# The recurrence's n in a PSUM bank of its own, and the expert weights' spread in the banks of the up products

## The edit

The tile n_ (128x16, f32) leaves SBUF for a new PSUM bank g_N. The bank of W is given up: W[0] and W[1] are now the upper halves of U0 and U1. So the up products of a pair wait for the weightings of the pair before, each spread product has its own signal, and Gelu waits for the spread of its own bank instead of for the up products. The factors of the spread (sel16, cs) grow from 48 to 128 partitions, the added ones zero; the products with bw1 and bw2 still take 48.

```diff
-        n_, omz, zh, zn = (sb(k, [128, B]) for k in ("n", "omz", "zh", "zn"))
+        omz, zh, zn = (sb(k, [128, B]) for k in ("omz", "zh", "zn"))
...
-        sel16 = mb("sel16", [48, NP, 2, 128], F16)
+        sel16 = mb("sel16", [128, NP, 2, 128], F16)
...
-        cs = [mb(f"cs{u}", [48, TW], F16) for u in (0, 1)]
+        cs = [mb(f"cs{u}", [128, TW], F16) for u in (0, 1)]
...
-        A_, B_, W, Y = (bank("m_" + k) for k in "ABWY")
+        n_ = bank("g_N")[:, 0:B]
+        A_, B_, Y = (bank("m_" + k) for k in "ABY")
         U = [bank("m_U0"), bank("m_U1")]
+        W = [u[:, TW:2 * TW] for u in U]
...
                         if p or not (isinstance(n, int) and n == 0):
                             pe.wait_ge(on["gelu_done"], n * NE + 2 * p)
+                            pe.wait_ge(on["weighted"], n * NE + 2 * p)
...
                         last.then_inc(on["up_done"], 1)
-                        if p or not (isinstance(n, int) and n == 0):
-                            pe.wait_ge(on["weighted"], n * NE + 2 * p)
                         for a in (0, 1):
-                            last = mm(W[:, TW * a:TW * a + TW], sel16[:, p, a, :], cs[par][:])
-                        last.then_inc(on["spread"], 1)
+                            mm(W[a], sel16[:, p, a, :], cs[par][:]).then_inc(on["spread"], 1)
...
-                    mm(Y[:, 0:TW], bw1[:], cs[parity(AT_B2, odd)][:], stop=False)
-                    mm(Y[:, 0:TW], bw2[:], cs[parity(AT_B2, odd)][:], start=False, stop=False)
+                    mm(Y[:, 0:TW], bw1[:], cs[parity(AT_B2, odd)][0:48], stop=False)
+                    mm(Y[:, 0:TW], bw2[:], cs[parity(AT_B2, odd)][0:48], start=False, stop=False)
...
-                A(n_[:], pre_n[:, :, 1], ACT.Tanh, scale=unscale).then_inc(n_ready, 1)
+                A(n_, pre_n[:, :, 1], ACT.Tanh, scale=unscale).then_inc(n_ready, 1)
...
-                        act.wait_ge(on["spread"], (n - 1) * NP)
+                        act.wait_ge(on["spread"], (n - 1) * NE)
...
-                            act.wait_ge(on["up_done"], n * NP + p + 1)
+                            act.wait_ge(on["spread"], n * NE + 2 * p + a + 1)
...
-                V.tensor_tensor(zn1[:], n_[:], omz[:], ALU.mult).then_inc(zn1_ready, 1)
-                V.tensor_tensor(zn[:], n_[:], omz[:], ALU.mult).then_inc(zn_ready, 1)
+                V.tensor_tensor(zn1[:], n_, omz[:], ALU.mult).then_inc(zn1_ready, 1)
+                V.tensor_tensor(zn[:], n_, omz[:], ALU.mult).then_inc(zn_ready, 1)
...
-                            dve.wait_ge(on["spread"], n * NP + p + 1)
+                            dve.wait_ge(on["spread"], n * NE + 2 * p + a + 1)
...
-                            V.tensor_tensor(hm[a][:], hg[a][:], W[:, TW * a:TW * a + TW], ALU.mult).then_inc(on["weighted"], 1)
+                            V.tensor_tensor(hm[a][:], hg[a][:], W[a], ALU.mult).then_inc(on["weighted"], 1)
```

## The computation

```python
def step(h, xt):                       # 3168 steps, forward and in reverse
    gh = h @ w_hh.T + b_hh
    r = sigmoid(xt[:, :H] + gh[:, :H])
    z = sigmoid(xt[:, H:2*H] + gh[:, H:2*H])
    n = tanh(xt[:, 2*H:] + r * gh[:, 2*H:])
    h_new = (1.0 - z) * n + z * h
    return h_new, h_new
...
g = sigmoid(concat([fwd_out, rev_out]) @ gate_w.T + gate_b)
out = (g * fwd_out + (1.0 - g) * rev_out) @ out_w.T + out_b + residual
...
for e in range(8):                     # combine: softmax weights of the top 2, else 0
    h = gelu(tokens @ w1[e] + b1[e])
    out = out + combine[:, e:e+1] * (h @ w2[e] + b2[e])
```

## Where the time went without the edit

| what | value |
|---|---|
| time, median of 3 | 9145.3 us (9139.25 to 9149.15) |
| the profiled execution's own time; its span | 9137.85 us; 9136.0 us |
| busy: PE, DVE, ACT, POOL | 83%, 73%, 57%, 34% |
| 3300 to 6000 us, recurrence alone: busy PE, DVE, ACT, POOL; granted clock | 1963.90, 1720.51, 1174.48, 3.19 us of 2700; 0.51 |
| 6200 to 9100 us, with the mixture: the same | 2673.68, 2398.04, 1509.21, 1392.35 us of 2900; 0.56 |

### Profiler output for the unedited kernel

One profiled execution on the slowest core, in us unless ns is written; L12 is line 12 of the kernel. 1 busy time (PEld: TensorE's weight loads), 2 busy tenths in 40 slices (PEclk: granted clock), 3 DMA queues, 4 the chain that ended last, 5 costly groups with the idle time before them and its releaser, 6 DMA issues.

```text
span 9136.0 us, 304193 instructions
## 1 busy us (share of the span) xinstructions
PE 7585.4 (83%) x108937; PEld 4814.0 (53%) x108937; DVE 6705.7 (73%) x30668; ACT 5230.8 (57%) x15394; POOL 3130.1 (34%) x3998
## 2 busy tenths in 40 slices
PE   7888888888888546777777777789999999999998
PEld 4555554455555213444444444456666666666665
DVE  6777776777777556666666666678888888888886
ACT  6777777677777554444444444445555555555554
POOL 4555554555555100000000000034444444444444
PEclk9999999999999765555555555555555555555555
DMA  0000000000000241000000000011111111111110
GB/s 22 12 13 12 13 12 16 14 21 19 19 19 20 77 129 45 11 10 11 10 11 10 11 10 11 10 24 25 25 25 25 25 24 25 25 25 25 24 25 22
DMA packets 610239, 208.46 MB, mean 23 GB/s; under 512 B 426976, under 2 KB 609424, under 8 KB 609696
## 3 DMA queue, kind: packets, MB, share of 16 engines
q1 hardware_dynamic: 609824, 202.09, 8.9%
HBM read 98.30 MB, written 103.55 MB: 22 GB/s over the span
## 4 chain that ended last, share of the span: by engine, by line
PE 39%; DVE 15%; ACT 5%; issue 3%; POOL 0%; DMA 0%; SPq 0%; DVEq 0%; POOLq 0%; ACTq 0%
PE g_G L1070 28%; DVE g_pre_n L1356 5%; ACT g_rz L1236 5%; PE m_A L1137 4%; PE m_Y L1137 4%; DVE g_zh L1365 3%; DVE g_zh L1362 2%; DVE g_zn L1370 2%; DVE g_zn L1368 1%; PE m_U L1137 1%; PE m_B L1137 1%; DVE g_zh L1363 1%; DVE g_zn L1367 1%; PE m_W L1137 1%; DVE m_hm L1460 0%
## 5 line engine op out<-in xcount | busy, mean ns | idle before, releaser
L1070 PE MATMUL g_G<-g_zh,g_wz 128*128 128x16 f16 (+1 forms) x28503 | 1625.9, 184 | 716.3 <-DVE g_zh L1362 612.3
L1236 ACT ACTIVATE g_rz<-g_G 128x32 f32<-128x32 f32 x3168 | 633.2, 200 | 2681.3 <-PE g_G L1070 2675.4
L1070 PEld LDWEIGHTS g_G<-g_zh,g_wz 128*128 128x128 f16 x28503 | 1328.7, 110 | 1555.2 <-DVE g_zh L1362 1211.0
L1070 PE MATMUL g_G<-g_zn,g_wh 128*128 128x16 f16 (+1 forms) x28503 | 1587.4, 181 | 129.7 <-DVE g_zn L1370 106.4
L1356 DVE TENSOR_TENSOR_SCAN g_pre_n<-g_rz,g_G 128x32 f32<-128x32 f32 x3168 | 700.0, 221 | 1188.2 <-ACT g_rz L1236 1163.3
L1070 PEld LDWEIGHTS g_G<-g_zn,g_wh 128*128 128x128 f16 x28503 | 1187.1, 105 | 277.2 <-DVE g_zn L1370 163.0
L484 POOL TENSOR_TENSOR s<-s,mx 128x784 f32<-128x784 f32 x512 | 866.4, 1692 | 945.7 <-DVE mx L568 917.1
L1517 POOL TENSOR_TENSOR m_dif<-m_fw,m_rv 128x128 f32<-128x128 f32 x198 | 89.8, 453 | 2947.7 <-DMA m_rv<-hist 2932.0
L1238 ACT ACTIVATE g_omz<-g_rz,g_half_s 128x16 f32<-128x16 f32 x3168 | 974.6, 308 | 103.7 <-ACT g_rz L1236 0.6
L1070 PE MATMUL g_G<-g_x,g_wi 128*128 128x128 f16 x3564 | 979.9, 330 | 0.0
L491 POOL TENSOR_TENSOR pn<-ex,rc 128x784 f32<-128x784 f32 x512 | 771.5, 1507 | 467.9 <-DVE rc L576 467.9
(11 more groups left out here) (230 smaller groups left out, 14467.3 us busy)
## 6 DMA issues: line engine op xcount, KB each, us to landing
hist<-g_h SPq DMA_DIRECT2D x396, 64.0 KB, 2.0
m_res<-resid SPq DMA_DIRECT2D x198, 64.0 KB, 1.9
m_rv<-hist SPq DMA_DIRECT2D x396, 32.0 KB, 2.0
m_fw<-hist SPq DMA_DIRECT2D x396, 32.0 KB, 2.0
out<-m_y SPq DMA_DIRECT2D x198, 64.0 KB, 1.6
tok<-xo SPq DMA_DIRECT2D x64, 196.0 KB, 2.0
b_x<-tok SPq DMA_DIRECT2D x56, 224.0 KB, 3.1
resid<-b_res SPq DMA_DIRECT2D x56, 224.0 KB, 2.0
```

The lines of the kernel that those rows point to most:

```text
L1070: return nc.tensor.matmul(dst, a, b, start=start, stop=True, skip_group_check=True)
L1236: A(rz[:, :, :, 1], RZ[u][:, :, j, :], ACT.Tanh, scale=0.5 * unscale).then_inc(rz_ready, 1)
```

## Measured

Faster: a run takes 1.3% less time than it did.

The kernel after takes 9028.86 us (9022.24 to 9036.43), the kernel before 9145.25 us; the ratio is 0.9874, with an interval of 0.9856 to 0.9891. So it is 116 us faster, three times the forecast gain of 40 us, and under the range's lower end of 9065 us. The profiled execution took 9022.24 us, its span is 9020.4 us.

A forecast was written before the change was run, and what follows sets the result against it. The prediction took GpSimd's stretching of the products with n, on or near the second half's chain, as the limit: 55 ns over 1584 steps, 87 us, 40 us kept, all else nothing. Predicted 9105 us, range 9065 to 9145.

The forecast's parts named there:

- forecast gain of 40 us: Recurrence's second half, with the mixture: a bit less than half of the products' 87 us counted as kept.
- the mechanism: Second half: with n in PSUM, the products with n lose their excess of 9 and 46 ns, like the weighting.
- more than half of the escaped waiting comes back at zn2: Second half: zn2, 0.2 us later, often meets the GpSimd operation its forerunner escaped; 40 of 87 us kept.
- the first half gains nothing: Recurrence's first half, without the mixture: neither n nor zn on the chain, so no gain over its steps.
- the term that the prediction put at nothing in both halves: Both halves: only the second half's excess of 9 and 46 ns counted, no saving on products with nobody in their way.
- the spread's move, counted as nothing: Up products wait for a weighting four steps older, Gelu for the spread; costs little, quicker weight loading counted as nothing.
- The other side: PSUM accesses to n some 100 ns longer, 40 ns reaching each of 3168 steps: 9232 us; slower by over 0.2%: 0.09.

## Looking back

### Why the prediction was wrong

The main cause of the 116 us: with n in PSUM, VectorE's two products with n read only one operand from SBUF and are no longer held by running GpSimd operations. With the whole change but n left in SBUF, the kernel took 9172.66 us; with n in PSUM 9028.86, 144 us less. With GpSimd's operations cut to one element per partition, so that they hold nobody, the same step gave only 51 us (8651.27 to 8599.99). So some 93 of the 144 us are escapes from GpSimd, and 51 come from shorter steps without any GpSimd operation in the way. Counted in the profiled executions from step to step of the recurrence, n in PSUM gives 26 us in the first half and 115 in the second, and with GpSimd cut short 21 and 40; by this count the escapes are 75 us. The split is only as good as the cut kernels, in which the whole mixture waits less for GpSimd. The spread's move takes 36 us back (9172.66 against 9136.94 us).

**Right: the mechanism.** The prediction said that the products escape GpSimd's operations as the weighting does, a VectorE product that reads one operand from PSUM. Counted in the timeline over some 500 steps, 6500 to 7500 us, 3.6% of the first products and 11.1% of the second took over 0.24 us before, none after. With the other factor of the products, omz, in PSUM instead of n the kernel took 9031.1 us, so it is the one SBUF operand less that counts, whichever factor it is.

**Wrong: that more than half of the escaped waiting comes back at zn2.** zn2, the difference of two SBUF operands, was expected to meet the GpSimd operation that the product no longer waits for, so only 40 of 87 us were counted; the escapes were worth 75 to 93. Over the 500 steps from 6500 to 7500 us the time above 0.17 us in stretched instructions fell by 17 and 43 ns a step for the two products, and rose by 8 (74 to 82) for zn2; against the kernel with the whole change but n in SBUF, over 6500 to 8500 us, it rose by 14 (69 to 83). So a seventh to a fifth came back, not over a half. The meeting that the prediction feared does take place: in the kernel after, 218 of 1042 steps have a product beside a GpSimd operation that would have held it over 0.24 us, and in nearly all of these steps zn2 starts while that operation still runs. But less of it is left, and only 44% of these zn2 take over 0.24 us. What the prediction left out is that a held product had delayed zn2 into the next GpSimd operation: in the kernel before, zn2 took over 0.24 us in 64% of the steps with a held product and in 20% of the others. The two nearly cancel: zn2 was stretched in 26.4% of all steps before and in 25.0% after. The instructions ahead of the products count for little: zh2 lost 20 ns a step of such time (155 to 135), and the two instructions that make zh just before it took 8 of them back.

**Wrong: that the first half gains nothing.** The chain of waits showed neither n nor zn there, and the prediction took this as spare time. It gained 20 us, from 1.546 to 1.533 us a step, and this term failed about as much as the one on zn2. Averaged over 38 steps of the timeline from 5000 us on, zn2 started 1.030 us after the first tanh's start and the next tanh 0.517 us after zn2; in the kernel after (39 steps) it is 1.013 and 0.520. The second interval stays, so the step follows zn2, by the last three products, which wait for it in the code; the chain counts these among TensorE's products. The two products themselves took 167 and 163 ns instead of 176 and 168 even with nobody in their way, which the prediction didn't count at all. The earlier end of the tanh can give no more than 4 ns of it, as the first product starts 0.735 us after the first tanh before and 0.731 us after. With GpSimd cut short, n in PSUM gave 21 us in the first half and 40 in the second, so the term that the prediction put at nothing in both halves measures 51 to 61 us. Why the second half gets more of it is open.

**Mis-sized: the spread's move, counted as nothing.** Moved, and with 128 partitions, it costs 36 us while n is in SBUF; the 128 partitions alone cost 17 (9154.3 against 9136.94). What makes the other 18 us isn't settled. In this variant ScalarE stands idle before Gelu 87.0 us of 2000 against 29.9 in the kernel before, most of it waiting for the spread, as the changed wait would have it. But no run took that wait away by itself, and in the two profiled executions the recurrence is only 5 us longer with the spread moved than with the 128 partitions alone.

**The other side** named by the prediction, dearer accesses to PSUM at 9232 us, had the wrong sign: ScalarE's tanh took 187 ns instead of 216, and the products' mean fell. The Trainium skill, page "ScalarE: Activation LUTs", section "Step-by-step: what each stage is for", says that ScalarE's writes to PSUM are quicker than those to SBUF; the trace agrees, with 29 ns. That saving isn't what makes the gain, since with the tanh at 216 ns and omz in PSUM the time is the same.

**The clock isn't the cause.** It went from 0.56 to 0.71 with the mixture. With n in PSUM and the spread on 64 partitions it stayed at 0.56, and the kernel took 9028.76 us all the same. Whether the higher clock gives a little that the 128 partitions take away isn't shown.

### What to carry to other kernels

Where GpSimd works beside a latency-bound loop on VectorE, look at the single durations: instructions with two SBUF operands that end when a GpSimd operation ends are being held, and one operand in PSUM, either one, freed them here without making them longer. The bank has to come from somewhere: moving the spread out of its own, with 128 partitions, cost 36 of the 144 us. Follow such a wait forward before discounting it, on both sides: the successor may meet the operation that was escaped, but a held instruction also pushes its successors into the next one. Don't put what an instruction saves with nobody in its way at nothing; over 3168 steps 13 ns are 41 us. A line that the chain of waits doesn't name may still set the step; compare the interval from it to the step's end between two kernels.

### What the runs showed of the hardware

- TensorE's granted clock hung on the partitions of a small product: with n in PSUM it was 0.56 with the spread on 64 partitions and 0.71 with 128, and with n in SBUF 0.56 with 48 and 0.61 with 128. No kernel was faster with the higher clock: 9028.86 us against 9028.76 with n in PSUM, where TensorE then waited longer for VectorE, and 9154.3 against 9136.94 with n in SBUF.
- VectorE's 128x16 product with one operand in PSUM took 163 ns, with both in SBUF 168, nobody in its way (the one with the f16 result 167 and 176); ScalarE's writes to PSUM took 29 to 30 ns less than those to SBUF (187 against 216 ns for the tanh, 278 against 308 for omz).
- With n in SBUF, cutting GpSimd's operations short took 521 us off (9172.66 to 8651.27 us), though GpSimd itself is busy for only 47% of the stage with the mixture.
